# An NNMF loop on one core: GpSimd's low part of h made without waiting for VectorE's guess

## The chip, the cores and the metric

The kernel runs on one core of one Trainium2 chip. The metric is the time of the whole kernel on the device in microseconds: the median of several runs, lower being better. Beside the runs there is one profiled execution, with its own time and a trace of every instruction.

## What is computed

The input is 8 images of 48 channels of 56 x 56 pixels. The part that fills most of the time is the first layer, a non-negative matrix factorisation with a grouped 3 x 3 convolution (4 groups, weights w, 25 iterations):

```python
def body(i, h):
    recon = conv_transpose2d(h, w, padding, groups)
    ratio = x / (recon + EPS)
    h = h * conv2d(ratio, w, padding, groups)
    h = h / (h.sum(axis=1, keepdims=True) + EPS)
    return h
return lax.fori_loop(0, n_iterations, body, h0)
```

Ahead of it stands a normalisation over channels with a relu; behind it come a GELU layer, a linear attention and a quantised feed-forward layer over the same pixels. The change touches only the factorisation's loop.

## The kernel before

The function `nnmf` does the first layer in two stages. `prepare` makes x, the weights and the first of the 25 iterations. `iterate` does the other 24 for all 8 images: 24 x 8 = 192 updates of one image, numbered q. `layers` does the rest.

An image lies in SBUF as 8 rows x 12 channels of one group = 96 partitions (plus 24 partitions of halo rows, 120 in all), with 4 groups x 392 pixels = 1568 elements in each. A float32 tensor goes into TensorE as two parts of a narrower type: a high part, made by ScalarE as a rounded copy, and a low part, the difference, made by GpSimd. So each convolution of one group is 3 taps x 3 products (high x high, high x low taps, low x high) = 9 matmuls (`filtered`, line 109), and one update has 36 for the reconstruction and 36 for the second convolution.

The updates are pipelined by hand. Each engine has a function `step`, and `pipeline` calls it for one step after another, most of them in a hardware loop. In step s an engine does update s for the early part of the work and updates s-1 to s-4 for the later parts (`st.task(lag)`; task(-1) is the update that comes next). Each engine works through its own list strictly in order; semaphores tie the lists together. One step has, engine by engine:

- TensorE: the reconstruction of update q into banks 0 to 3, in two halves of two groups; the sum over channels for update q-4, into the bank of the last group of the second convolution (`SUM_BANK`); the second convolution of update q-2 into banks 4 to 7. Ahead of the last group it waits until snorm of update q-4 has been made out of the sums in that bank.
- ScalarE: for each half of the reconstruction the logarithm (L662) and the exponential (L665) that make a first 1/recon, `rinv`; between the two halves h_hi (L676) of the next update; then the same pair for the sums (L684, L686), then ratio_hi (L692) of update q-1.
- VectorE: for each half the guess = xn x rinv (L704) and the Newton term in PSUM (L706); between the halves pair_sum (L717) and group_sum (L722) of update q-3, which add the four groups; then for the sums L728 and snorm (L733) of update q-4; the ratio (L742, two halves); h times the second convolution (L748, two halves); h times snorm (L753).
- GpSimd: h_lo = h - h_hi of the next update (L771), then ratio_lo = ratio - ratio_hi of update q-1 (L776).
- SyncE: the halo copies of the ratio and of h, two DMAs each.

L704, L717, L722 and L753 on VectorE have both inputs in SBUF; L706, L728, L733, L742 and L748 have one of the two in PSUM. GpSimd's two instructions read two tensors in SBUF.

What GpSimd's order of work hangs on before the change: at the head of a step it waits for both halves of that step's guess, then for h_hi of the next update, then makes h_lo; then it waits for ratio_hi and makes ratio_lo.

Of the kernel before, what the change touches and what calls it, by code (L numbers as in the profile page):

```python
# [92 lines left out]
def rows_of(tile):  # L93
    return tile.rearrange("p g (b w) -> p (g b) w", w=SIDE)
# [490 lines left out]
def pipeline(nc, engine, step):  # L585

    for s in range(FIRST, HEAD):
        step(Step(s))
    with engine.Fori(0, TURNS) as turn:
        for j in range(IMAGES):  # L590
            step(Step(HEAD + j, turn))
    for s in range(HEAD + TURNS * IMAGES, LAST):
        step(Step(s))


def iterate(nc, sem, T, h_dram):
# [11 lines left out]
    S = {n: sem(n) for n in names}  # L608
# [7 lines left out]
    with nc.Block() as block:  # L616
# [141 lines left out]
        @block.gpsimd  # L758
        def _(pool):

            for tile in (h_hi, h_lo):
                sides = tile[:].rearrange("p a b w -> p (a b) w")[:, :, 0:PADDED:PADDED - 1]
                pool.memset(sides.bitcast(F32), 0.0).then_inc(sides_zero, 1)

            def step(st):
                if (task := st.task(0)) is not None:
                    pool.wait_ge(S["guess_ready"], 2 * task[2] + 2)
                if (task := st.task(-1)) is not None:
                    n, _, q = task
                    pool.wait_ge(S["h_hi_ready"], q + 1)  # L770
                    pool.tensor_tensor(h_lo[:, n % 2, :, 1:1 + SIDE], rows_of(h[:, n]), h_hi[:, n % 2, :, 1:1 + SIDE].bitcast(F32),  # L771
                                       ALU.subtract).then_inc(S["h_lo_ready"], 1)
                if (task := st.task(LAG_HI)) is not None:
                    n, _, q = task
                    pool.wait_ge(S["ratio_hi_ready"], q + 1)
                    pool.tensor_tensor(ratio_lo[:, n % 2, :, 1:1 + SIDE], rows_of(ratio[:, n % 2]),  # L776
                                       ratio_hi[:, n % 2, :, 1:1 + SIDE].bitcast(F32), ALU.subtract)\
                        .then_inc(S["ratio_lo_ready"], 1)

            pipeline(nc, pool, step)  # L780
# [691 lines left out]
```

## Time and profile before

| what | us |
|---|---|
| median of 3 runs | 3537.69 (3526.93 to 3538.24) |
| the profiled execution, its own time | 3524.62 |
| its span, first to last instruction | 3522.9 |
| TensorE matmuls busy | 3260.6 (93%) |
| VectorE busy | 2883.1 (82%) |
| ScalarE busy | 1884.3 (53%) |
| GpSimd busy | 1556.2 (44%) |

The loop of `iterate` lies from about 265 to 2960 us of the span. In rows from the trace the first number is the start in us from the span's first instruction, the second the duration in us, then engine, line, operation, written tile <- read tiles and shapes; a bracket at the end is time in which the engine stood idle just before, and the instruction that ended it. PE is TensorE, DVE VectorE, ACT ScalarE, POOL GpSimd. Matmuls overlap one another, so the distance between two starts says more of their pace than the duration.

### The profile page before, as it was taken

The numbers are of one execution on the slowest core, as the hardware profiler recorded it, in microseconds if no ns is written. First come the engines' busy times: TensorE is split into PE (matmuls) and PEld (weight loads), VectorE is DVE, ScalarE is ACT, GpSimd is POOL, SyncE is SP. The second block draws the span as 40 slices with busy tenths as digits, with TensorE's granted clock in tenths as the row PEclk, the third lists the DMA queues.
The fourth block names the chain that finished last, engine by engine and source line by source line (L and its number), as shares of the span: only waits on it lengthen the run. The fifth ranks groups of instructions, "written<-read, shape, count | busy, mean of one in ns | idle before, by whom it ended". The sixth has DMA issues, their size and how long they took to land. (4 is left out here: it accounts for less than half of the span.)

```text
span 3522.9 us, 46080 instructions
## 1 busy us (share of the span) xinstructions
PE 3260.6 (93%) x16286; PEld 2640.8 (75%) x16286; DVE 2883.1 (82%) x3230; ACT 1884.3 (53%) x2238; POOL 1556.2 (44%) x618
## 2 busy tenths in 40 slices
PE   4758999999999999999999999999999995888886
PEld 2446888888888888888888888888888884544552
DVE  3865989989989999899899999899899995576663
ACT  3424555555555555555555555555555552797783
POOL 4643544444444445445445444444444452333330
PEclk8878999999999999999999999999999997999995
DMA  5000111111111111111111111111111114110200
GB/s 114 11 13 10 20 20 18 19 19 18 19 19 18 19 19 18 19 19 18 19 18 19 19 18 19 19 18 19 19 18 19 19 24 83 28 28 14 41 14 14
DMA packets 88108, 80.73 MB, mean 23 GB/s; under 512 B 43062, under 2 KB 86910, under 8 KB 86910
## 3 DMA queue, kind: packets, MB, share of 16 engines
q1 hardware_dynamic: 87102, 80.15, 14.8%
q8 instruction: 25, 0.41, 0.0%
q14 instruction: 21, 0.17, 0.0%
q10 hardware_dynamic: 960, 0.00, 0.0%
HBM read 19.85 MB, written 14.49 MB: 10 GB/s over the span
## 5 line engine op out<-in xcount | busy, mean ns | idle before, releaser
L771 POOL TENSOR_TENSOR h_lo<-h,h_hi 120x1568 fp32r<-120x1568 f32 x192 | 634.3, 3304 | 1404.1 <-DVE guess L704 1402.9
L662 ACT ACTIVATE rinv<-banks,bias 96x784 f32<-96x784 f32 x384 | 349.9, 911 | 1239.2 <-PE banks L109 1227.0
L109 PE MATMUL banks<-ratio_hi,taps_hi 120*96 120x392 f32 x2412 | 899.9, 373 | 16.3 <-DVE ratio_lo L560 8.4
L109 PE MATMUL banks<-ratio_lo,taps_hi 120*96 120x392 f32 x2412 | 841.4, 349 | 0.0
L109 PE MATMUL banks<-ratio_hi,taps_lo 120*96 120x392 f32 x2412 | 839.0, 348 | 0.0
L109 PE MATMUL banks<-h_hi,taps_hi 120*96 120x392 f32 x2304 | 798.8, 347 | 25.7 <-POOL h_lo L771 25.7
L109 PE MATMUL banks<-h_hi,taps_lo 120*96 120x392 f32 x2304 | 797.9, 346 | 0.0
L109 PE MATMUL banks<-h_lo,taps_hi 120*96 120x392 f32 x2304 | 795.5, 345 | 0.0
L776 POOL TENSOR_TENSOR ratio_lo<-ratio,ratio_hi 120x1568 fp32r<-120x1568 f32 x192 | 633.8, 3301 | 13.1 <-ACT ratio_hi L692 13.1
L704 DVE TENSOR_TENSOR guess<-xn,rinv 96x784 f32<-96x784 f32 x384 | 373.0, 971 | 275.5 <-ACT rinv L665 275.5
L753 DVE TENSOR_TENSOR h<-h,snorm 96x1568 f32<-96x1568 f32 x192 | 562.5, 2929 | 0.1
L109 PEld LDWEIGHTS banks<-ratio_hi,taps_hi 120*96 120x96 f32 x2412 | 394.3, 163 | 101.0 <-issue 43.4
L109 PEld LDWEIGHTS banks<-ratio_hi,taps_lo 120*96 120x96 f32 x2412 | 395.4, 164 | 82.7 <-issue 32.3
L109 PEld LDWEIGHTS banks<-ratio_lo,taps_hi 120*96 120x96 f32 x2412 | 393.7, 163 | 53.9
L109 PEld LDWEIGHTS banks<-h_hi,taps_hi 120*96 120x96 f32 x2304 | 373.1, 162 | 75.7 <-issue 26.9
L109 PEld LDWEIGHTS banks<-h_lo,taps_hi 120*96 120x96 f32 x2304 | 374.4, 163 | 50.2
L109 PEld LDWEIGHTS banks<-h_hi,taps_lo 120*96 120x96 f32 x2304 | 374.0, 162 | 49.1
L706 DVE SCALAR_TENSOR_TENSOR banks<-banks,rinv 96x784 f32<-96x784 f32 x384 | 372.9, 971 | 0.0
L748 DVE TENSOR_TENSOR h<-banks,h 96x784 f32<-96x784 f32 x384 | 353.6, 959 | 5.4 <-PE banks L109 5.2
L742 DVE SCALAR_TENSOR_TENSOR ratio<-banks,guess 96x784 f32<-96x784 f32 x384 | 353.4, 959 | 0.0
L665 ACT ACTIVATE rinv<-rinv 96x784 f32<-96x784 f32 x384 | 330.2, 860 | 12.2
L676 ACT ACTIVATE h_hi<-h 120x1568 fp32r<-120x1568 f32 x192 | 288.7, 1504 | 7.0 <-PEq L184 7.0
(198 smaller groups left out, 3350.7 us busy)
## 6 DMA issues: line engine op xcount, KB each, us to landing
ratio<-ratio SPq DMA_DIRECT2D x400, 63.0 KB
h<-h SPq DMA_DIRECT2D x384, 63.0 KB
xn<-x_scratch SPq DMA_DIRECT2D x32, 147.0 KB
h_scratch<-h SPq DMA_DIRECT2D x64, 73.5 KB
x_in<-in_x SPq DMA_DIRECT2D x8, 588.0 KB, 9.7
h_in<-h_scratch SPq DMA_DIRECT2D x8, 588.0 KB, 13.5
out<-result SPq DMA_DIRECT2D x8, 588.0 KB, 6.3
x_scratch<-in_x SPq DMA_DIRECT2D x8, 294.0 KB, 6.2
```

What stands on the lines that cost most here:

```text
L109: last = pe.matmul(out, T[taps][:, kind, t, :], v[:, g * BLOCKS:(g + 1) * BLOCKS, at:at + SIDE], start=(n == 0), stop=(n == 3 * TAPS - 1))
L662: act.activation(half(rinv, k), bank_half(RECON, k), ACT.Ln, bias=bias[:, 1:2])\
L665: act.activation(half(rinv, k), half(rinv, k), ACT.Exp, scale=-1.0).then_inc(S["rinv_ready"], 1)
L676: act.activation(h_hi[:, n % 2, :, 1:1 + SIDE], rows_of(h[:, n]), ACT.Copy).then_inc(S["h_hi_ready"], 1)
L704: dve.tensor_tensor(half(guess, k), half(xn[:, st.task(0)[0]], k), half(rinv, k), ALU.mult)\
L706: dve.scalar_tensor_tensor(bank_half(RECON, k), bank_half(RECON, k), EPS_NMF, half(rinv, k), ALU.add, ALU.mult).then_inc(S["newton_ready"], 1)
L742: dve.scalar_tensor_tensor(half(ratio[0:CORE, n % 2], k), bank_half(RECON, k), 2.0, half(guess, k), ALU.subtract, ALU.mult, reverse0=True) ...
L748: dve.tensor_tensor(half(h[0:CORE, n], k), bank_half(UPDATE, k), half(h[0:CORE, n], k), ALU.mult)\
L753: dve.tensor_tensor(h[0:CORE, n], h[0:CORE, n], snorm[:].unsqueeze(1).to_broadcast([CORE, GROUPS, BW]), ALU.mult).then_inc(S["h_ready"], 1)
L771: pool.tensor_tensor(h_lo[:, n % 2, :, 1:1 + SIDE], rows_of(h[:, n]), h_hi[:, n % 2, :, 1:1 + SIDE].bitcast(F32), ALU.subtract).then_inc(S ...
L776: pool.tensor_tensor(ratio_lo[:, n % 2, :, 1:1 + SIDE], rows_of(ratio[:, n % 2]), ratio_hi[:, n % 2, :, 1:1 + SIDE].bitcast(F32), ALU.subt ...
```

## The change

GpSimd's step no longer waits for the guess. Its other two waits, for h_hi and for ratio_hi, stay.

```diff
@@ -763,8 +763,6 @@
             def step(st):
-                if (task := st.task(0)) is not None:
-                    pool.wait_ge(S["guess_ready"], 2 * task[2] + 2)
                 if (task := st.task(-1)) is not None:
                     n, _, q = task
                     pool.wait_ge(S["h_hi_ready"], q + 1)
```

## Rows read from the trace of the kernel before

**Rows 1.** Windows, middle of the loop: length, busy us per engine, PEclk, DMA share, GB/s
```profile
335.00:2925.00 2590.00, 2590.00 (x13832) 2236.23 (x13831) 2344.97 (x2430) 1375.63 (x1495) 1227.44 (x374) 1.00 0.14 19
```

**Rows 2.** Groups by line, same stretch: count | busy us, mean ns | idle before
```profile
L109 PE MATMUL banks<-h_hi,taps_hi 120*96 120x392 f32 x2243 | 774.7, 345 | 0.0
...
L771 POOL TENSOR_TENSOR h_lo<-h,h_hi 120x1568 fp32r<-120x1568 f32 x187 | 618.0, 3305 | 1363.7 <-DVE guess L704 1363.7
...
L753 DVE TENSOR_TENSOR h<-h,snorm 96x1568 f32<-96x1568 f32 x187 | 553.6, 2960 | 0.0
```

**Rows 3.** Timeline of VectorE, one step of the loop
```profile
1511.78 0.97 DVE L706 SCALAR_TENSOR_TENSOR banks<-banks,rinv 96x784 f32<-96x784 f32 x1
1512.66 0.96 DVE L717 TENSOR_TENSOR pair_sum<-h 96x784 f32<-96x784 f32 x1
1513.65 0.56 DVE L722 TENSOR_TENSOR group_sum<-pair_sum 96x392 f32<-96x392 f32 x1
1514.16 0.97 DVE L704 TENSOR_TENSOR guess<-xn,rinv 96x784 f32<-96x784 f32 x1
1515.06 0.97 DVE L706 SCALAR_TENSOR_TENSOR banks<-banks,rinv 96x784 f32<-96x784 f32 x1
1515.94 0.56 DVE L728 SCALAR_TENSOR_TENSOR banks<-banks,sinv 96x392 f32<-96x392 f32 x1
1516.54 0.56 DVE L733 SCALAR_TENSOR_TENSOR snorm<-banks,sinv 96x392 f32<-96x392 f32 x1
1517.02 1.84 DVE L742 SCALAR_TENSOR_TENSOR ratio<-banks,guess 96x784 f32<-96x784 f32 x2
...
1520.54 2.98 DVE L753 TENSOR_TENSOR h<-h,snorm 96x1568 f32<-96x1568 f32 x1
```

**Rows 4.** Timeline of ScalarE, the same step
```profile
1510.76 1.50 ACT L676 ACTIVATE h_hi<-h 120x1568 fp32r<-120x1568 f32 x1
...
1515.08 1.51 ACT L692 ACTIVATE ratio_hi<-ratio 120x1568 fp32r<-120x1568 f32 x1
```

**Rows 5.** Timeline of GpSimd, the same step
```profile
1515.30 3.31 POOL L771 TENSOR_TENSOR h_lo<-h,h_hi 120x1568 fp32r<-120x1568 f32 x1 [7.30 <-DVE guess L704]
1518.57 3.31 POOL L776 TENSOR_TENSOR ratio_lo<-ratio,ratio_hi 120x1568 fp32r<-120x1568 f32 x1
```

**Rows 6.** Timeline of TensorE: last convolution group's first matmul, the next step's first
```profile
1517.77 0.34 PE L109 MATMUL banks<-ratio_hi,taps_hi 120*96 120x392 f32 x1
...
1519.40 0.34 PE L109 MATMUL banks<-h_hi,taps_hi 120*96 120x392 f32 x1
```

**Rows 7.** Instructions of line 753: shortest, median and longest, in ns
```profile
L753 DVE TENSOR_TENSOR h<-h,snorm x192: 1776/2964/2985, 342.4 to 2959.6; 96x1568 f32<-96x1568 f32 x192
```

**Rows 8.** Timeline of VectorE and GpSimd in the stage before the loop
```profile
140.90 1.78 DVE L560 TENSOR_TENSOR ratio_lo<-ratio,ratio_hi 120x1568 fp32r<-120x1568 f32 x1
...
141.06 3.32 POOL L303 TENSOR_TENSOR pair_sum<-h 96x784 f32<-96x784 f32 x1 [4.09 <-DVE h L553]
...
142.59 3.43 DVE L496 SCALAR_TENSOR_TENSOR ratio<-newton,guess 96x1568 f32<-96x1568 f32 x1
```

**Rows 9.** Timeline at the loop's start: the first h_hi and h_lo
```profile
263.66 1.51 ACT L676 ACTIVATE h_hi<-h 120x1568 fp32r<-120x1568 f32 x1 [6.97 <-PEq L184]
...
265.25 3.25 POOL L771 TENSOR_TENSOR h_lo<-h,h_hi 120x1568 fp32r<-120x1568 f32 x1 [1.21 <-ACT h_hi L676]
```

**Rows 10.** Timeline of TensorE ahead of and in the loop's first steps
```profile
254.57 0.61 PE L332 MATMUL banks<-sum_hi,ones_r 96*96 96x392 f32 x1 [5.30 <-DVE sum_lo L527]
...
283.84 0.61 PE L109 MATMUL banks<-h_hi,taps_hi 120*96 120x392 f32 x1 [6.26 <-POOL h_lo L771]
...
287.18 0.35 PE L109 MATMUL banks<-h_hi,taps_lo 120*96 120x392 f32 x1
...
298.37 0.61 PE L109 MATMUL banks<-h_hi,taps_hi 120*96 120x392 f32 x1 [6.26 <-POOL h_lo L771]
...
304.30 0.34 PE L109 MATMUL banks<-h_hi,taps_hi 120*96 120x392 f32 x1
```

## The prediction

> **What bounds the kernel now.** I read four views, in this order. First the busy time of each engine over the middle of the loop, from 335 to 2925 us: TensorE is busy for all 2590.00 us at a granted clock of 1.00, VectorE for 2344.97, GpSimd for 1227.44 [rows 1]. Then the groups by line for the same stretch: no matmul there has idle time in front of it, and GpSimd stands idle for 1363.7 us ahead of 187 h_lo instructions, every time until VectorE's guess [rows 2]. So the change removes a long wait (7.3 us a step), but one on an engine that bounds nothing. A step takes 2590.00 / 187 = 13.85 us, all of it matmuls. Here the reader is to see that an earlier h_lo cannot by itself give anything inside the loop. What it can do is move GpSimd's work to another place in the step. So the third view is one step in order of time [rows 3 to 6], and the fourth is what happens where GpSimd and VectorE work at once [rows 7, 8].
>
> **What GpSimd's place in the step does.** VectorE's h times snorm (L753) takes 2964 ns at the median and 1776 ns at the least, with the same shape each time [rows 7]. In the step shown it begins at 1520.54, takes 2.98 and ends at 1523.52 [rows 3]; GpSimd's ratio_lo, from 1518.57 for 3.31 us [rows 5], lies over its first part and ends 1.64 us earlier. The section before the loop shows the same cleanly [rows 8]: VectorE's L560 runs from 140.90 to 142.68; GpSimd's pair_sum begins at 141.06, takes 3.32 us and ends at 144.38, which is 1.70 after L560's end; VectorE's L496, next in line at 142.59, takes 3.43 us and ends at 146.02, again 1.64 after GpSimd's end. Each stood still until the other had finished, and between two VectorE instructions it was the waiting GpSimd instruction that came next. L560, L496 and L753 all have two inputs in SBUF. An instruction with one input in PSUM is left alone: L706 takes 0.97 us at 1515.06 with h_lo beside it, and 0.97 at 1511.78 without [rows 3, 5]. The Trainium skill (SBUF — State Buffer, section Who interferes with whom) says that a VectorE instruction with two SBUF inputs contends with a GpSimd instruction that reads SBUF, that the first one holds the shared ports for its whole length and that the other is blocked. By that rule the removed wait was what held h_lo off VectorE's two-input instructions, and the trace agrees (2964 against 1776 ns).
>
> Now the wait's effect shows: h_lo begins at 1515.30, just as the second guess ends, and lies beside L706, L728, L733 and L742, each with an input in PSUM [rows 3, 5].
>
> **The change, worked out for that step.** It removes one semaphore wait a step on GpSimd and adds no instruction, wait or DMA. The waits that are left are on ScalarE: h_hi for h_lo, ratio_hi for ratio_lo.
>
> h_lo: h_hi ends at 1510.76 + 1.50 = 1512.26 [rows 4]. At the start of the loop, where h_lo has no guess to wait for, it begins 0.08 us after h_hi's end [rows 9]. So h_lo runs from 1512.34 to 1515.65, and not from 1515.30.
>
> pair_sum (L717, two SBUF inputs) comes up at 1512.66, 0.32 after h_lo, and is blocked. A blocked instruction ended 1.64 us after its blocker where it takes 1.78 alone, so the wait hides 0.14 of it; pair_sum, 0.96 alone, ends 0.82 after h_lo, at 1516.47. Behind it in VectorE's queue stand group_sum (L722, from 1516.50 to 1517.06), the second guess (L704, comes up at 1517.01), L706, L728, snorm (L733), L742, L748 and L753.
>
> ratio_lo: ratio_hi ends at 1515.08 + 1.51 = 1516.59 [rows 4], so ratio_lo asks at about 1516.66. group_sum is then under way and the second guess has not come up. As in [rows 8], GpSimd comes next: from 1517.06 for about 3.17 (3.31 less the 0.14) to 1520.23. The guess, with two SBUF inputs, ends at 1521.06, and what follows keeps the spacing of [rows 3]: L706 at 1520.99, L728 at 1521.87, L733 at 1522.47, ended at 1523.03 and not at 1517.10.
>
> Who waits for that: the second convolution writes its last group to the bank in which snorm's sums lie, and holds that group's first matmul until snorm is made. That matmul starts now at 1517.77 [rows 6], 0.67 us after snorm's end. That slack is the whole cover of VectorE's delay. With snorm at 1523.03 TensorE is late by 5.26 us in every step and idle for about as long. Nothing gives it back: what follows hangs on the matmuls behind it, in the same order and distance (the ratio, the next thing that TensorE needs of VectorE, is begun 0.48 after L733 as now, ahead of the last group's end 1.63 after its start). L753 no longer meets ratio_lo, which saves VectorE about 1.1 us, but at a place where nobody waits for it. The ratio's halo DMAs are issued behind L742 and the ones of h behind L753; both slide along with VectorE, and their readers on ScalarE slide with TensorE.
>
> The clock: TensorE waits some 5 us in each step. At present it never waits there, so the price comes from waits elsewhere. After 5.30 us idle the next matmul takes 0.61 us, as it does after 6.26; after the first wait of 6.26 the next 10 matmuls take 287.18 - 283.84 = 3.34 us, after the second the next 18 take 304.30 - 298.37 = 5.93 us [rows 10], a spacing of 0.33, the lower of the two levels (1.2 GHz). At a granted clock of 1.00 (2.4 GHz) it is 0.18: 9 matmuls from 1517.77 to 1519.40 [rows 6]. So 10 lose 1.5 us and 18 lose 2.6. They lie on the path: 9 matmuls of the last group and 18 of the next reconstruction come ahead of the next logarithm on ScalarE. The ends are nothing and 2.6; I take the middle of the two waits, 2.05, as the nearest row (5.30) starts slow too.
>
> Sum: 5.26 + 2.05 = 7.31 us a step, times 187 steps = 1367 us. The profiled execution took 3524.62 us, so 4892 us. The median of the runs is 13 us (0.4%) above that execution; I leave that out, as it is small beside the rest. Without the clock's part it is 187 x 5.26 = 984, so 4508 us; with 18 slow matmuls in every step 187 x 7.86 = 1470, so 4995, and a few tenths a step for releasing the late matmul bring 5040.
>
> **The rivals.**
>
> *Only h_lo gets in the way.* Whether ratio_lo blocks too hangs on 0.35 us: it asks at 1516.66, and the second guess comes up at 1517.01. If the guess is first, L706 follows at 1517.91, L728 at 1518.79 and L733 at 1519.39, ended at 1519.95, and ratio_lo lies beside L706 to L742. TensorE is late by 1519.95 - 1517.77 = 2.18 us a step: 187 x 2.18 = 408, so 3932 us (4213 with 10 slow matmuls a step). For it: the margin is small. Against it: a pause of ScalarE would have to be added in front of ratio_hi, and none is.
>
> *Not slower.* If a waiting GpSimd instruction came up only when VectorE has no two-input instruction next in line, h_lo would be passed by pair_sum, group_sum and the second guess, and begin at about 1515.13, where the removed wait put it. Then nothing moves in the loop, and only the two waits of 6.26 us ahead of it [rows 10] can shrink, by 12.5 us at most: 3512 to 3525 us. It decides at 1512.34: h_lo must ask behind pair_sum's claim, over 0.32 us later than I have it, and lose each time after. Against it: in [rows 8] GpSimd got in between two such instructions. The same time comes out if nothing blocks at all and the two engines pass each other freely. The Trainium skill (Advanced Engine Details and Errata, Mode Summary) says that GpSimd instructions and VectorE's two-port instructions block each other; taken as a rule on those modes alone, it leaves fp32 additions and products of two tensors free. By that rule the rows of L753 should show one length, and they show two.
>
> *The wait was not the last one.* If another held h_lo, nothing would change either. The idle time ends at the guess in all 187 cases [rows 2] and h_hi is 3 us earlier, so this gets no more than a share of the case above.
>
> **How the numbers follow.** Both block: 0.74, at 4892 us, own range 4500 to 5040. Only h_lo blocks: 0.13, at 3932. Not slower: 0.09, of which 0.06 within 0.3% (about what a measurement of this kernel can tell from no change, some 10.6 us) and 0.03 faster by more, if both early waits vanish. Slower in another way, with a third collision or a time between or above: 0.04. Slower is then 0.74 + 0.13 + 0.04 = 0.91. The range of the first case alone holds about 0.69, so it has to reach to the second: 3930 to 5040 holds about 0.82.
>
> **What would show it.** In the changed kernel's profile h_lo should begin about 0.1 us after h_hi; pair_sum should take near 3.8 us instead of 0.96; ratio_lo should begin its record beside group_sum and the second guess take near 4 us; L753 should fall to 1.78; TensorE should show a wait of some 5 us ahead of the convolution's ratio_hi matmuls, ended by snorm L733, and a granted clock below 1.00 in the loop. Wrong is the forecast if pair_sum stays at 0.96, or if the second guess does (then it is the first rival), or if TensorE's wait comes from anything but snorm.

## The result and the profile after

The changed kernel takes 4873.22 us (median of 4 runs, 4870.19 to 4875.92) against 3536.56 for the kernel before on the same chip: 1.379 times as long, with a 95% interval of 1.377 to 1.381. The profiled execution has a span of 4871.2 us.

First the windows of the changed kernel from 500 to 3000 us, in the middle of the loop (columns as in [rows 1]):

```profile
500.00:3000.00 2500.00, 1891.52 (x8817) 1585.60 (x8816) 2063.29 (x1548) 878.95 (x955) 812.61 (x239) 0.88 0.09 12
```

The row that answers to it had TensorE busy without a break at a granted clock of 1.00 [rows 1]. Now TensorE stands for 608.5 of 2500 us and the clock is 0.88. The waits of the same stretch say for what (engine, line, what it waited for: total us, times, longest):

```profile
POOL h_lo L769 <- ACT h_hi L676: 1577.3, 120, 14.2
...
PE banks L109 <- DVE snorm L733: 608.5, 119, 5.3
...
POOL ratio_lo L774 <- ACT ratio_hi L692: 122.2, 119, 1.1
```

GpSimd's wait is longer than before (13.1 us a step, for h_hi), and nothing suffers from it; TensorE, which waited for nothing before [rows 2], waits once in each of 119 steps for snorm, 5.1 us each time. 119 steps in 2500 us are 21.0 us a step, against 13.85 before.

One step of the changed kernel, VectorE's timeline (answers to [rows 3]):

```profile
2009.25 0.97 DVE L706 SCALAR_TENSOR_TENSOR banks<-banks,rinv 96x784 f32<-96x784 f32 x1
2010.13 3.80 DVE L717 TENSOR_TENSOR pair_sum<-h 96x784 f32<-96x784 f32 x1
2013.97 0.56 DVE L722 TENSOR_TENSOR group_sum<-pair_sum 96x392 f32<-96x392 f32 x1
2014.46 4.02 DVE L704 TENSOR_TENSOR guess<-xn,rinv 96x784 f32<-96x784 f32 x1
...
2019.88 0.56 DVE L733 SCALAR_TENSOR_TENSOR snorm<-banks,sinv 96x392 f32<-96x392 f32 x1
```

GpSimd's timeline of that step (answers to [rows 5]):

```profile
2009.81 3.30 POOL L769 TENSOR_TENSOR h_lo<-h,h_hi 120x1568 fp32r<-120x1568 f32 x1 [12.76 <-ACT h_hi L676]
2014.13 3.52 POOL L774 TENSOR_TENSOR ratio_lo<-ratio,ratio_hi 120x1568 fp32r<-120x1568 f32 x1 [1.03 <-ACT ratio_hi L692]
```

and TensorE's (answers to [rows 6]):

```profile
2015.05 0.35 PE L109 MATMUL banks<-ratio_lo,taps_hi 120*96 120x392 f32 x1
2020.50 0.64 PE L109 MATMUL banks<-ratio_hi,taps_hi 120*96 120x392 f32 x1 [5.10 <-DVE snorm L733]
2020.93 0.53 PE L109 MATMUL banks<-ratio_hi,taps_lo 120*96 120x392 f32 x1
```

Read the three together. h_lo begins 0.32 us ahead of pair_sum and ends at 2013.11; pair_sum ends at 2013.93, 0.82 later. ratio_lo begins inside group_sum, 0.33 us ahead of the second guess, and ends at 2017.65; the guess ends at 2018.48, 0.83 later. Most of each long record is standing still: both instructions finish only after GpSimd is done. snorm is late by both amounts, and TensorE's last convolution group starts 5.45 us after its predecessor where 0.19 would be normal, and the matmuls behind it follow at a spacing of 0.43 and 0.33 instead of 0.18.

L753 no longer meets ratio_lo (shortest, median and longest ns; answers to [rows 7]):

```profile
L753 DVE TENSOR_TENSOR h<-h,snorm x192: 1776/1778/1787, 366.4 to 4309.8; 96x1568 f32<-96x1568 f32 x192
```

It gives back 1.2 us a step, behind the point for which TensorE waits.

### The profile page after: what moved, and what is told of

It is laid out like the page before. It is cut to its first block and busy times, and to the rows that moved or that the text cites. A ratio compares the mean times of both kernels' runs of the same rounds, so it can differ in the third digit from the quotient of the medians.

```text
span 4871.2 us, 45932 instructions
## 1 busy us (share of the span) xinstructions
PE 3641.4 (75%) x16286; PEld 2892.8 (59%) x16286; DVE 3797.1 (78%) x3230; ACT 1885.0 (39%) x2238; POOL 1606.1 (33%) x618
## 5 line engine op out<-in xcount | busy, mean ns | idle before, releaser
L109 PE MATMUL banks<-ratio_hi,taps_hi 120*96 120x392 f32 x2412 | 1024.2, 425 | 972.6 <-DVE snorm L733 955.9
L704 DVE TENSOR_TENSOR guess<-xn,rinv 96x784 f32<-96x784 f32 x384 | 933.5, 2431 | 583.1 <-ACT rinv L665 583.1
L109 PEld LDWEIGHTS banks<-ratio_hi,taps_hi 120*96 120x96 f32 x2412 | 451.3, 187 | 1133.5 <-DVE snorm L733 1024.8
L109 PE MATMUL banks<-ratio_hi,taps_lo 120*96 120x392 f32 x2412 | 944.2, 391 | 0.0
L109 PE MATMUL banks<-ratio_lo,taps_hi 120*96 120x392 f32 x2412 | 940.9, 390 | 0.0
L109 PE MATMUL banks<-h_hi,taps_hi 120*96 120x392 f32 x2304 | 842.3, 366 | 29.1 <-DVE ratio L742 16.0
L717 DVE TENSOR_TENSOR pair_sum<-h 96x784 f32<-96x784 f32 x192 | 716.9, 3734 | 0.0
L109 PEld LDWEIGHTS banks<-ratio_hi,taps_lo 120*96 120x96 f32 x2412 | 460.3, 191 | 88.4 <-issue 32.3
L109 PEld LDWEIGHTS banks<-ratio_lo,taps_hi 120*96 120x96 f32 x2412 | 459.0, 190 | 70.5
L753 DVE TENSOR_TENSOR h<-h,snorm 96x1568 f32<-96x1568 f32 x192 | 341.4, 1778 | 0.1
```

Of the source, the lines that this page charges most:

```text
L109: last = pe.matmul(out, T[taps][:, kind, t, :], v[:, g * BLOCKS:(g + 1) * BLOCKS, at:at + SIDE], start=(n == 0), stop=(n == 3 * TAPS - 1))
L704: dve.tensor_tensor(half(guess, k), half(xn[:, st.task(0)[0]], k), half(rinv, k), ALU.mult)\
L717: dve.tensor_tensor(pair_sum[:], half(h[0:CORE, n], 0), half(h[0:CORE, n], 1), ALU.add)\
L753: dve.tensor_tensor(h[0:CORE, n], h[0:CORE, n], snorm[:].unsqueeze(1).to_broadcast([CORE, GROUPS, BW]), ALU.mult).then_inc(S["h_ready"], 1)
```

## The experiments

Theory: a GpSimd instruction that reads SBUF and a VectorE instruction with two SBUF inputs exclude each other for their whole length, whichever has asked first goes first, and the delay of snorm is what TensorE pays, with a lower clock on top. Rivals: the meeting of two engines in one tensor; any GpSimd work in SBUF; a cost that goes with how early h_lo starts; some other cause behind the clock's share.

### Only h_lo free

```diff
                     pool.wait_ge(S["ratio_hi_ready"], q + 1)
+                    if st.task(0) is not None:
+                        pool.wait_ge(S["guess_ready"], 2 * st.task(0)[2] + 2)
                     pool.tensor_tensor(ratio_lo[...
```

> The changed kernel, but ratio_lo on GpSimd now waits for both halves of the guess; h_lo stays free. So only h_lo can meet VectorE's two-input instructions. Theory (one engine stands still while the other holds the ports): pair_sum still takes 3.8 us, the second guess is back at 0.97, snorm is late by 2.18 us a step, so 3537 + 187 x 2.18 = 3944 us, and up to 4225 if 10 matmuls a step run at the lower clock after the shorter wait. Rival 1 (the early h_lo by itself costs it all, ratio_lo nothing): 4873. Rival 2 (only ratio_lo's meeting with the guess matters): 3537.

Measured: 4135.89 us, ratio 1.170 (1.168 to 1.172). One step in VectorE's timeline:

```profile
2018.10 3.81 DVE L717 TENSOR_TENSOR pair_sum<-h 96x784 f32<-96x784 f32 x1
2021.94 0.56 DVE L722 TENSOR_TENSOR group_sum<-pair_sum 96x392 f32<-96x392 f32 x1
2022.42 0.96 DVE L704 TENSOR_TENSOR guess<-xn,rinv 96x784 f32<-96x784 f32 x1
```

pair_sum takes 3.79 us on the mean of 147 and the guess 0.97; TensorE waits 2.05 us a step for snorm (301.3 us in 147). Steps take 16.1 us or about 17.6; the shorter are 2.26 above 13.85, where 2.18 was expected. The longer ones are those in which the wait is followed by slow matmuls, 0.33 us apart instead of 0.18: 10 or 11 of them behind four of the six waits from 2000 to 2110 us, and 9 to 11 behind 89 of 146 waits from 500 to 3000. Both rivals are out: the early h_lo does not cost it all, and ratio_lo's meeting with the guess is not all that matters. The collision with pair_sum alone costs less than half of the whole.

### Waiting for pair_sum, or for group_sum, in place of the guess

```diff
-                if (task := st.task(0)) is not None:
-                    pool.wait_ge(S["guess_ready"], 2 * task[2] + 2)
+                if (task := st.task(LAG_PAIR)) is not None:
+                    pool.wait_ge(S["pair_ready"], task[2] + 1)
```

> The kernel before, but GpSimd waits for pair_sum in place of the guess. h_lo then asks about 0.1 us after group_sum has begun and ahead of the second guess. Theory (a waiting GpSimd instruction gets in between two VectorE instructions and is then not shared): pair_sum at 0.96 us, the second guess at about 4.0 us, ratio_lo behind it and clear of everything, snorm late by 2.4 us a step, so 3537 + 187 x 2.4 = 3986 us, and up to 4270 if 10 matmuls a step run at the lower clock. Rival 1 (VectorE's row of two-input instructions isn't broken up): 3537. Rival 2 (the cost goes with how early h_lo starts, 1.5 us earlier instead of 3): about half of the change's, 4200.

The other kernel has `group_ready` in the same place.

> The kernel before, but GpSimd waits for group_sum in place of the guess. h_lo asks about 0.6 us later than with the wait for pair_sum, when the second guess has already begun. Theory: h_lo stands still until the guess ends and then lies where the guess's wait put it; all of VectorE's instructions keep their lengths, 3537 us, within 0.3%. Rival 2 (the cost goes with how early h_lo starts, 0.9 us earlier): some 400 us more.

Measured: 4202.41 us (ratio 1.191, 1.188 to 1.194) with pair_sum, 3525.63 us (ratio 0.9999, 0.9985 to 1.0012) with group_sum. With pair_sum, VectorE's timeline has

```profile
2011.80 0.56 DVE L722 TENSOR_TENSOR group_sum<-pair_sum 96x392 f32<-96x392 f32 x1
2012.33 4.03 DVE L704 TENSOR_TENSOR guess<-xn,rinv 96x784 f32<-96x784 f32 x1
```

and GpSimd's

```profile
2011.92 3.60 POOL L771 TENSOR_TENSOR h_lo<-h,h_hi 120x1568 fp32r<-120x1568 f32 x1 [10.25 <-DVE pair_sum L717]
2015.49 3.99 POOL L776 TENSOR_TENSOR ratio_lo<-ratio,ratio_hi 120x1568 fp32r<-120x1568 f32 x1
```

h_lo asks while group_sum runs, gets in ahead of the guess and holds it for 3 us; ratio_lo, right behind h_lo, then finds the guess already waiting and stands still for 0.7 us itself (3.99). With group_sum, h_lo asks 0.21 us after the guess has begun. GpSimd's timeline of that kernel:

```profile
2008.74 3.92 POOL L771 TENSOR_TENSOR h_lo<-h,h_hi 120x1568 fp32r<-120x1568 f32 x1 [6.65 <-DVE group_sum L722]
```

and VectorE's:

```profile
2008.53 0.97 DVE L704 TENSOR_TENSOR guess<-xn,rinv 96x784 f32<-96x784 f32 x1
```

Now h_lo stands for 0.6 us, and the guess keeps its 0.97. About half a microsecond in when h_lo asks decides between 677 us and nothing. The time with pair_sum alone would also fit the rival of a cost that goes with how early h_lo starts, which gave 4200; the run with group_sum, for which that rival gave some 400 us more, rules it out. The order of asking is what counts. The time with pair_sum lies 216 us above the 3986 of the wait alone, within what was given for the lower clock; its granted clock is 0.93 from 500 to 3000 us.

### Other tensors

```diff
-                    pool.tensor_tensor(h_lo[...], rows_of(h[:, n]), h_hi[...].bitcast(F32), ALU.subtract)
+                    high = h_hi[...].bitcast(F32)
+                    pool.tensor_tensor(h_lo[...], high, high, ALU.subtract)
...
-                    pool.tensor_tensor(ratio_lo[...], rows_of(ratio[:, n % 2]), ratio_hi[...].bitcast(F32), ALU.subtract)
+                    high = ratio_hi[...].bitcast(F32)
+                    pool.tensor_tensor(ratio_lo[...], high, high, ALU.subtract)
```

> The changed kernel, but GpSimd makes h_hi - h_hi and ratio_hi - ratio_hi, so the low parts come out as zero and are left out of the sums; it reads no tensor that VectorE reads, for the same time as before. Theory (the kind of the instructions decides, not the tensors): pair_sum 3.8 us, second guess 4.0 us, 4873 us. Rival (two engines meet in the same tensor h, which pair_sum and h_lo both read): pair_sum 0.96 us and 3537 to 3950 us.

Measured: 3894.3 us, ratio 1.102 (1.099 to 1.104): the forecast of 4873 missed. VectorE's timeline:

```profile
2002.93 3.30 DVE L717 TENSOR_TENSOR pair_sum<-h 96x784 f32<-96x784 f32 x1
2006.27 0.56 DVE L722 TENSOR_TENSOR group_sum<-pair_sum 96x392 f32<-96x392 f32 x1
2006.76 0.96 DVE L704 TENSOR_TENSOR guess<-xn,rinv 96x784 f32<-96x784 f32 x1
```

and GpSimd's:

```profile
2002.61 2.80 POOL L770 TENSOR_TENSOR h_lo<-h_hi 120x1568 fp32r<-120x1568 f32 x1 [7.87 <-ACT h_hi L676]
2006.94 3.44 POOL L775 TENSOR_TENSOR ratio_lo<-ratio_hi 120x1568 fp32r<-120x1568 f32 x1 [1.53 <-ACT ratio_hi L692]
```

pair_sum is blocked although no tensor is shared, until 0.82 us after h_lo's end. But an instruction that reads one tensor twice took 2.80 us and not 3.30; pair_sum and group_sum came 0.5 us earlier, the guess came up at 2006.76, ahead of ratio_lo at 2006.94, and it was ratio_lo that stood (3.44 against 2.80). That is the first rival of the prediction, brought about by half a microsecond. It is cheaper than the 4136 of only h_lo free: TensorE waits 1.56 us a step for snorm (245.8 us in 158) and not 2.05, and slow matmuls follow 13 of 157 waits and not 89 of 146. The run could not tell kind from tensor for the second collision, so the next kernel has two different inputs, of which VectorE reads neither; its low parts hold something else:

```diff
+            taps = T["taps_hi"][:].rearrange("p a t m -> p (a t m)")[:, 0:GB * SIDE]
+            taps = taps.rearrange("p (b w) -> p b w", w=SIDE).bitcast(F32)
...
+                    pool.tensor_tensor(h_lo[...], taps, h_hi[...].bitcast(F32), ALU.mult)
...
+                    pool.tensor_tensor(ratio_lo[...], taps, ratio_hi[...].bitcast(F32), ALU.mult)
```

> The changed kernel, but GpSimd makes taps x h_hi and taps x ratio_hi instead of the two differences, so the low parts hold something else and the result is not the factorisation's. It reads two different tensors, as in the changed kernel, but none that VectorE reads; in the run with h_hi - h_hi the two inputs were one tensor and the instruction took only 2.80 us, which let the second guess past. Theory (kind and length of the instructions decide, not the tensors): h_lo at 3.3 us, pair_sum 3.8, second guess 4.0, 4873 us. Rival (the meeting in one tensor adds something): the second guess at 0.97 us, or a time near the 3894 of that run.

Measured: 4849.37 us, ratio 1.373 (1.367 to 1.379). VectorE's timeline:

```profile
2013.77 3.81 DVE L717 TENSOR_TENSOR pair_sum<-h 96x784 f32<-96x784 f32 x1
2018.10 4.02 DVE L704 TENSOR_TENSOR guess<-xn,rinv 96x784 f32<-96x784 f32 x1
```

pair_sum is at 3798 ns at the median, the second guess at 4.02 us in this step, and h_lo takes 3.30 again. All but 24 us of the loss is there without a shared tensor; the instructions' kind and length make it.

### Writes only

```diff
-                    pool.tensor_tensor(h_lo[:, n % 2, :, 1:1 + SIDE], ...
+                    pool.tensor_tensor(h_lo[:, n % 2, :, 1:2], ...
+                    pool.memset(h_lo[:, n % 2, :, 2:1 + SIDE].bitcast(F32), 0.0).then_inc(S["h_lo_ready"], 1)
...
+                    pool.memset(ratio_lo[:, n % 2, :, 2:1 + SIDE].bitcast(F32), 0.0).then_inc(S["ratio_lo_ready"], 1)
```

> The changed kernel, but GpSimd fills h_lo and ratio_lo with zeros (all but one column in 56, which is still a difference), so the low parts are left out of the sums; its two instructions a step then only write SBUF, for an estimated 1.4 us each (24 x 1792 zeros took 1.59 us ahead of the loop). They still begin right behind h_hi and ratio_hi. Theory (it is the reads of both engines that exclude each other): pair_sum at about 1.0 to 1.2 us although the fill lies beside it, no wait of TensorE for snorm, 3537 us. Rival (any GpSimd work in SBUF stops a VectorE instruction with two SBUF inputs): pair_sum takes about 2 us, the end of the fill plus 0.82, and about 1 us of delay a step eats the slack of 0.67, so 3590 to 3800 us.

Measured: 3518.62 us, ratio 0.996 (0.993 to 0.998). GpSimd's timeline in the loop:

```profile
2004.93 0.29 POOL L769 TENSOR_TENSOR h_lo<-h,h_hi 120x28 fp32r<-120x28 f32 x1 [7.93 <-ACT h_hi L676]
2005.15 1.40 POOL L771 MEMSET h_lo<- 120x1540 f32 x1
```

and VectorE's:

```profile
2005.25 0.96 DVE L717 TENSOR_TENSOR pair_sum<-h 96x784 f32<-96x784 f32 x1
2006.25 0.56 DVE L722 TENSOR_TENSOR group_sum<-pair_sum 96x392 f32<-96x392 f32 x1
```

The fill covers the whole of pair_sum, which keeps its 0.96 us. (Of the 18 us less than the kernel before, some 3 lie in the two early waits of TensorE, 4.75 us here instead of 6.26; the rest was not followed up.) So GpSimd's early place is harmless as long as it only writes, and the reads of both engines are what exclude each other. The Trainium skill (SBUF — State Buffer, section Who interferes with whom) says just this: a VectorE instruction with two SBUF inputs contends with a GpSimd instruction that reads SBUF and not with one that only writes it. Both halves agree with these rows (0.96 beside the fill, 3.80 beside h_lo).

### Work in place of the wait

```diff
-                        last = filtered(pe, T, CONV, UPDATE + g, g, ratio_hi[:, n % 2], ratio_lo[:, n % 2])
+                        for _ in range(4 if g == GROUPS - 2 and st.task(LAG_SUM) is not None else 1):
+                            last = filtered(pe, T, CONV, UPDATE + g, g, ratio_hi[:, n % 2], ratio_lo[:, n % 2])
```

> The changed kernel, but TensorE makes the third group of the second convolution four times in a row, into the same bank with the same result: 27 matmuls more a step, about 4.95 us at full clock, in the place where it waits for snorm. Theory (of the 7.2 us a step that the change costs, 5.3 are the wait for snorm and 2 the lower clock behind it): the wait falls to about 0.2 us, the granted clock goes back to 1.00, and in spite of the added work the time falls to 3537 + 187 x 5.3 = about 4530 us. Rival (the 2 us are something else that follows the wait, and the clock falls anyway): 4873 us or more.

Measured: 4699.86 us, ratio 1.330 (1.327 to 1.332). TensorE has 27 matmuls more in every full step, and the kernel is 173 us faster than the changed one; but 4530 was missed by 170 us. The windows from 500 to 3000 us show the clock back at 0.99:

```profile
500.00:3000.00 2500.00, 2410.06 (x12578) 2041.06 (x12577) 2151.52 (x1621) 913.93 (x992) 852.58 (x249) 0.99 0.10 14
```

and TensorE's waits of that stretch:

```profile
PE banks L109 <- issue: 70.6, 32, 2.6
PE banks L109 <- DVE snorm L734: 12.1, 60, 0.4
```

In seven steps out of eight the snorms follow each other at 19.2 us, as in these rows of VectorE's timeline:

```profile
2012.49 0.56 DVE L734 SCALAR_TENSOR_TENSOR snorm<-banks,sinv 96x392 f32<-96x392 f32 x1
2031.72 0.56 DVE L734 SCALAR_TENSOR_TENSOR snorm<-banks,sinv 96x392 f32<-96x392 f32 x1
```

In the eighth it is 25.7 to 26.0 us, and TensorE stands with nothing that the profile names ("issue"), two times in each turn of the loop of 8 steps. The DMA queues say what it is:

```profile
q8 instruction: 219, 3.59, 0.3%
```

That queue, named for instructions, had 25 packets and 0.41 MB in the kernels before and after, none of them between 600 and 2800 us. Here nine come in each turn of 160.7 us, one of them at each of the two pauses: the longer loop body is loaded again in each turn. Apart from this a step costs 19.24 - 13.85 = 5.39 us more than before, snorm's delay, and the changed kernel's 21.0 less 19.24 is the clock's share, 1.8 us. The rival of another cause is out.

## Why the prediction was right, and where it was off

**The bound and the lock.** Nothing inside the loop could get faster, as TensorE was the bound; and the two-input rows, blocked until 0.82 us after GpSimd's end, came out as taken from the stage before the loop. That the kind of instruction makes it was argued from rows then and is shown now, by the fill (no block), by the taps (block without a shared tensor) and by h_lo alone.

**The second collision.** The prediction put it on a margin of 0.35 us, with 0.13 for the other outcome. The trace has 0.33 (2014.13 against 2014.46), so the order came out as worked out; but with h_lo shorter by 0.5 us it came out the other way. Which outcome comes is settled by fractions of an instruction.

**The price of the wait.** 5.26 us a step were expected for snorm. In the changed kernel the last group's first matmul is 5.45 - 0.18 = 5.27 late, and the step of 19.24 us with TensorE kept busy has 5.39, the release included, which the prediction had put into a few tenths on top.

**The clock.** This term was mis-sized a little: 2.05 us were taken from two waits of 6.26 us, the comparison with the busy TensorE gives 1.8. (The 18 slow matmuls of the second wait lose 5.93 - 18 x 0.181 = 2.7 us, not 2.6, so the middle would have been 2.1.) Taking the middle was the weak step: the waits are followed by 9 slow matmuls (as at 2020.50) to 19 (as at 2061.61), by 9 after 47 of 119 and by 11.8 on the mean. The sum, 7.31 us a step, measured 7.15; the forecast of 4892 us is 19 us above the median.

**The first rival's price** was 3932 to 4213 us; its forced version took 4136. Its first figure left the clock out, and that was too low: 89 of 146 of its waits of 2.0 to 2.2 us were followed by slow matmuls.

**The rival that is not slower** falls with the wait for pair_sum: a waiting GpSimd instruction does get in between two VectorE instructions. Its place for a gain, the two early waits of 6.26 us, is empty as well. TensorE's timeline of the changed kernel there:

```profile
295.84 0.61 PE L109 MATMUL banks<-h_hi,taps_hi 120*96 120x392 f32 x1 [6.02 <-DVE ratio L742]
...
310.42 0.61 PE L109 MATMUL banks<-h_hi,taps_hi 120*96 120x392 f32 x1 [6.03 <-DVE ratio L742]
```

They are 0.2 us shorter and end now with the ratio, which is next in line and which h_lo has itself delayed by way of the second guess:

```profile
291.68 2.24 DVE L704 TENSOR_TENSOR guess<-xn,rinv 96x784 f32<-96x784 f32 x1 [1.43 <-ACT rinv L665]
```

## What to carry to other kernels

A wait on an engine that bounds nothing may be there for where it puts the engine's work and not for the data: before taking it out, lay the engine's instructions at their new place beside the neighbour's and look for pairs that exclude each other (GpSimd reading SBUF, VectorE with two SBUF inputs). GpSimd's reads belong beside VectorE's instructions with an input in PSUM; here a semaphore that costs nothing keeps them there, and the one behind group_sum does it as well as the one behind the guess. When the delay reaches TensorE, count the lower clock behind its waits as a term of its own: 1.8 us a step here, behind waits of 5.1 us.

## What had not been expected

A GpSimd difference of 120 x 1568 with both inputs the same tensor took 2.80 us instead of 3.30. Pauses of TensorE of only 2.0 to 2.2 us in a stream that is otherwise full were followed by 9 to 11 matmuls at the lower clock in 89 of 146 cases, pauses of 1.5 to 1.7 us in 13 of 157. And 27 matmuls more in each of the 8 steps of a loop body took the instruction queue from 25 to 219 packets and cost some 6.5 us in each turn.
